# State-space skip and residual on TensorE, a split last mixture block and a new mixture order

### Which function is being tuned?

```python
x = x + 0.5 * ffn(layernorm(x))                 # FFN0: silu(x W1) * (x W3), Hadamard, W2
x = x + state_space(layernorm(x))               # MAMBA
x = x + 0.5 * ffn(layernorm(x))                 # FFN1
x = x + 0.5 * moe(layernorm(x))                 # MOE0: 8 experts, top 2, one shared
x = x + attention(layernorm(x))                 # ATTN: 16 heads, causal, ALiBi
x = x + 0.5 * moe(layernorm(x))                 # MOE1

# the part of state_space that the change touches (16 states, 512 channels)
h_t = dA_t * h_{t-1} + dBx_t
y = einsum('bles,bls->ble', h, C) + xc * D      # xc * D is the skip term
out = (y * silu(z)) @ W_out.T

# the weights of the mixture
scores = sigmoid(x @ gate_w.T); top2 = top_k(scores, 2)
w = 2.5 * top2 / (sum(top2) + 1e-20)
```

### What does the change do?

In the state-space stage GpSimd builds four diagonal matrices of D once; TensorE opens each pair of sums with `diag(D) @ xc` in place of a zero product, and ScalarE copies the finished sums out. The first sequence's output banks are opened with `x` itself, so the residual is a copy on ScalarE. Behind the last step VectorE does half of the last product with C and multiplies the last sums by the gate straight from PSUM, and TensorE does both last sums ahead of the four output products. In the mixture stages the scores go to tokens between the two products of block 0, the order of the first blocks on ScalarE and VectorE changes, one small operation of the weights goes, and the last block runs in two halves of 256 tokens. The late head's transposes move from block 4 to 5, its projections from 5 to 6, its casts from 6 to 7; the early head's casts from block 2 to 4. The last output is stored in two parts.

```diff
+SUMS_OUT_AT, RESIDUAL_AT = DS + 3, 7
+LATE_NORM_AT, LATE_HEAD_AT, EARLY_CAST_AT = 4, 6, 4
 # TensorE
             def late_head(self, p, point):
-                if p == 4:
+                if p == LATE_NORM_AT + 1:
                     pe.wait_ge(S[MOE0]["prod"], HEAD + MM + SECOND_MIXED + 1)
                     self.norm_transpose(2 * ATTN + 1, point)
-                if p in (5, 6, 7):
-                    i = 2 * (p - 5) + point
+                if LATE_HEAD_AT <= p < LATE_HEAD_AT + 3:
+                    i = 2 * (p - LATE_HEAD_AT) + point
                     self.head_projection(0, i, LATE_BANKS[i], i)
...
                             self.input_product(bank(p % 2), w1h, m * P, P, UP_COLS, b)
+                            if p == 0:
+                                scores_to_tokens()
                             self.input_product(bank(2 + p % 2), w3h, m * P, P, UP_COLS, b).then_inc(s["up"], 1)
...
             def open_state_output(self, b):
                 for j in range(2):
-                    nc.tensor.matmul(bank(MAMBA_OUT[b][j]), ident_b[:, :], zero_b[:, :], start=True, stop=False)
+                    if b:
+                        nc.tensor.matmul(bank(MAMBA_OUT[b][j]), ident_b[:, :], zero_b[:, :], start=True, stop=False)
+                    else:
+                        nc.tensor.matmul(bank(MAMBA_OUT[b][j]), ident[:, :], x_tok[:, 2 * j * D:2 * (j + 1) * D],
+                                         start=True, stop=False)
...
-                def open_sums():
+                def open_sums(half):
+                    pe.wait_ge(skip_ready, 1)
                     for j in range(2):
-                        nc.tensor.matmul(bank(SUM_BANKS[j]), ident_b[:, :], zero_b[:, :],
-                                         start=True, stop=False)
+                        c = 2 * half + j
+                        nc.tensor.matmul(bank(SUM_BANKS[j]), skip[c], xc_of[b][c], start=True, stop=False)
...
                     pe.wait_ge(s["scan"], HEAD + 2 * (base + STEPS))
+                    add_state(STEPS - 2)
+                    pe.wait_ge(s["hc_last"], 1)
+                    add_state(STEPS - 1)
                     self.open_state_output(1)
-                    add_state(STEPS - 2)
-                    self.mamba_output(1, 0)
-                    add_state(STEPS - 1)
-                    self.mamba_output(1, 1)
-                    pieces(LOOPED, PIECES - 2)
-                    self.mamba_output(1, 2)
-                    self.mamba_output(1, 3)
-                    pieces(PIECES - 2, PIECES)
+                    for c in range(EC):
+                        self.mamba_output(1, c)
+                    pieces(LOOPED, PIECES)
                     self.idle_products(B_BANK, TAIL_PRODUCTS[0])
 # ScalarE
+                def sums_out(half, of=b):
+                    act.wait_ge(s["ys"], HEAD + of * STEPS + (half + 1) * DS)
+                    nc.scalar.activation(xc_of[of][2 * half], bank(SUM_BANKS[0]), ACT.Copy).then_inc(s["yr"], 1)
+                    for i, r in enumerate(HALF_ROWS):
+                        last = nc.scalar.activation(xc_of[of][2 * half + 1][r, :], bank(SUM_BANKS[1])[HALF_ROWS[1 - i], :],
+                                                    ACT.Copy)
+                    last.then_inc(s["yr"], 1)
...
                     step(t)
+                    if b == 1 and t == 1:
+                        sums_out(1, 0)
+                    if t == SUMS_OUT_AT:
+                        sums_out(0)
+                    if b == 1 and t == RESIDUAL_AT:
+                        act.wait_ge(down_done, 2 * MAMBA + 1)
+                        for h in range(2):
+                            last = nc.scalar.activation(x_tok[:, 2 * h * D:2 * (h + 1) * D], bank(MAMBA_OUT[0][h]), ACT.Copy)
+                        last.then_inc(resid_done, 1)
 # VectorE, state space
                     if b == 1 and t == 6:
-                        self.residual(2 * MAMBA, 0, 1.0, MAMBA_OUT[0])
+                        dve.wait_ge(resid_done, HEAD + 2 * MAMBA + 1)
...
-                    if t == DS + 2:
-                        add_skip(0)
                     times_b(t)
-                    if b == 1 and t == 0:
-                        add_skip(1, 0)
                     scan(t)
 # VectorE, mixture
-                self.times_gate(s, b, MM, 0, rows(0)).then_inc(s["prod"], 1)
-                self.route_weights(s, b, lambda: self.low(s, b, MM, 0, rows(0)), first_blocks)
+                self.route_weights(s, b, first_product, second_product)
...
-                    if p == 4 and late:
-                        self.norm(0, 2 * ATTN + 1)
+                    if late and p == LATE_NORM_AT:
+                        self.norm_statistics(0)
+                    if late and p == LATE_NORM_AT + 1:
+                        self.norm_scale(0, 2 * ATTN + 1)
...
+            def last_products(self, s, st, b):      # the last block's multiplications, in two halves
+                g = [gated[:, at + h * 2 * P:at + (h + 1) * 2 * P] for h in range(2)]
+                dve.wait_ge(L["silu"], n)
+                nc.vector.tensor_tensor(g[0], g[0], bank(2 + p % 2)[:, 0:2 * P], ALU.mult).then_inc(L["mixed"], 1)
...
 # the last store
+            store(0, 0, TC)
+            sp.wait_ge(L["res"], 1)
+            store(1, 0, 2)
+            sp.wait_ge(resid_done, HEAD + turn(MOE1, 1) + 1)
+            store(1, 2, TC)
 # GpSimd, ahead of the state-space passes
+            for c in range(EC):
+                d = c_D[:, c:c + 1].broadcast_to([P, 64])
+                for i, r in enumerate(HALF_ROWS):
+                    last = nc.gpsimd.tensor_tensor(skip[c][:, r], ident[:, HALF_ROWS[i ^ c % 2]], d, ALU.mult)
+            last.then_inc(skip_ready, 1)
```

More of the change, by code:

```diff
@@ L275, in build @@
         decay = [decays[:, i * 2 * T:(i + 1) * 2 * T] for i in range(D_SLOTS)]
+        skip = [skips[:, c * P:(c + 1) * P] for c in range(EC)]
         homes = [[t[:, c * T:(c + 1) * T] for c in range(EC)] for t in (xc, delta)]
@@ L572, in open_output, with down_chunk @@
                     nc.tensor.matmul(bank(5 + j), ident_b[:, :], zero_b[:, :], start=True, stop=False)
-            def down_chunk(self, s, b, count, p, rows, w2, at):
-                self.pe.wait_ge(s["hid"], HEAD + b * count + p + 1)
+            def down_chunk(self, s, b, count, p, rows, w2, at, halved=0, final=False):
+                if not halved:
+                    self.pe.wait_ge(s["hid"], HEAD + b * count + p + 1)
                 hi, lo = ring[p % RING]
                 for tc in range(TC):
+                    if halved and tc == 0:
+                        self.pe.wait_ge(L["hid"], halved)
+                    if halved and tc == 2:
+                        if final:
+                            last.then_inc(L["down"], 1)
+                        self.pe.wait_ge(s["hid"], HEAD + b * count + p + 1)
                     t = slice(tc * P, (tc + 1) * P)
@@ L736, in moe, with scores_to_tokens @@
                 score.then_inc(s["score"], 1)
+                def scores_to_tokens():
+                    pe.wait_ge(s["sig"], b + 1)
+                    for tc in range(TC):
+                        last = nc.tensor.matmul(bank(7)[:, tc * NE:(tc + 1) * NE],
+                                                sigT[0:NE, tc * P:(tc + 1) * P], ident[0:NE, 0:NE],
+                                                start=True, stop=True)
+                    last.then_inc(s["sigt"], 1)
                 def broadcast_weight(p, m):
@@ L768, in moe @@
                         self.head_values(1, p, 4, 5 + p)
[L769 to L775, removed]
                     if p == 2:
@@ L1246, in high, with last_gate, last_high @@
                     .then_inc(s["high"], 1)
+            def last_gate(self, s, st, b):
+                act, p = self.act, MM - 1
+                act.wait_ge(s["up"], (b + 1) * MM)
+                act.wait_ge(s["hid"], HEAD + b * MM + p - 1)
+                for h, done in enumerate((L["silu"], s["silu"])):
+                    c = slice(h * 2 * P, (h + 1) * 2 * P)
+                    nc.scalar.activation(gated[:, p % 2 * T + c.start:p % 2 * T + c.stop], bank(p % 2)[:, c], ACT.Silu)\
+                        .then_inc(done, 1)
+            def last_high(self, s, st, b):
+                act, p = self.act, MM - 1
+                act.wait_ge(s["used"], HEAD + b * (MM - 1) + p - RING + 1)
+                for h, (sm, count, done) in enumerate(((L["prod"], last_of(st, b), L["high"]),
+                                                       (s["prod"], HEAD + (b + 1) * MM, s["high"]))):
+                    act.wait_ge(sm, count)
+                    c = slice(h * 2 * P, (h + 1) * 2 * P)
+                    nc.scalar.activation(ring[p % RING][0][:, c], gated[:, p % 2 * T + c.start:p % 2 * T + c.stop],
+                                         ACT.Copy).then_inc(done, 1)
             def side_silu(self, b, i):
@@ L1372, in moe @@
                     self.head_values(1, 0, 4)
```

(41 more changed lines are left out.)

134 lines of the change are left out of this document (88 added, 46 removed).

### What did one profiled run look like?

How to read it: one execution, slowest core, us unless ns; L and a number is a source line. 1 busy time by engine, 2 the same in 40 slices (tenths; PEclk the granted TensorE clock), 3 DMA queues, 4 the chain that set the end, 5 groups by cost and what they waited for, 6 DMA issues and landing times.

```text
span 818.1 us, 10856 instructions
## 1 busy us (share of the span) xinstructions
PE 716.4 (88%) x4042; PEld 490.4 (60%) x4079; DVE 554.9 (68%) x966; ACT 396.8 (49%) x575; POOL 240.7 (29%) x182
## 2 busy tenths in 40 slices
PE   4899998875887798899998998996889998798997
PEld 3587564441334255557877876884547786435886
DVE  4544589999979999984457456358754646943543
ACT  3454597666465686742233243451476532274321
POOL 0000058776437577860996000001000000000000
PEclk9999999996699799999999999999899999999999
DMA  9300022212112222217001000043000242000000
GB/s 281 128 2 0 1 67 78 78 65 65 57 36 65 65 68 63 86 44 238 2 1 22 1 1 0 14 107 103 13 1 1 59 116 59 2 28 1 1 1 26
DMA packets 30593, 41.78 MB, mean 51 GB/s; under 512 B 3753, under 2 KB 19955, under 8 KB 30515
## 3 DMA queue, kind: packets, MB, share of 16 engines
q1 hardware_dynamic: 29290, 40.91, 16.6%
q10 hardware_dynamic: 1252, 0.19, 0.2%
HBM read 36.73 MB, written 4.26 MB: 50 GB/s over the span
## 4 chain that ended last, share of the span: by engine, by line
PE 54%; DVE 18%; issue 14%; ACT 6%; DMA 4%; SPq 2%; POOL 1%; DVEq 0%; ACTq 0%
PE PS L490 32%; DVE PS L1953 5%; PE PS L590 3%; DVE shared L1961 3%; PE PS L1070 3%; PE PS L1053 3%; PE PS L844 2%; ACT shared L1546 2%; PE PS L448 1%; PE PS L862 1%; DVE route L2006 1%; DMA scratch_k<-shared 1%; PE PS L824 1%; SPq L2218 1%; DMA shared<-in_L_ffn_W_dram 1%
## 5 line engine op out<-in xcount | busy, mean ns | idle before, releaser
L2264 POOL TENSOR_TENSOR shared<-shared,route 128x1024 f32<-128x1024 f32 x64 | 151.3, 2366 | 82.1 <-DVE shared L1961 75.3
L490 PE MATMUL PS<-xnT,weights_r 128*128 128x256 f32 (+1 forms) x732 | 150.7, 355 | 1.7 <-issue 1.5
L1961 DVE TENSOR_TENSOR_SCAN shared<-shared,PS 128x512 f32<-128x512 f32 x128 | 148.7, 1202 | 1.6 <-ACT shared L1490 1.4
L490 PE MATMUL PS<-xnT,work_r 128*128 128x512 f32 (+1 forms) x596 | 148.9, 398 | 0.2 <-DVE gated L1726 0.2
L490 PEld LDWEIGHTS PS<-xnT,weights_r 128*128 128x128 f32 x732 | 116.2, 196 | 50.1 <-issue 35.4
L490 PEld LDWEIGHTS PS<-xnT,work_r 128*128 128x128 f32 (+1 forms) x596 | 109.5, 188 | 24.1 <-DVE gated L1726 0.4
L1490 ACT ACTIVATE shared<-shared,cols 128x512 f32<-128x512 f32 x128 | 85.8, 715 | 31.5 <-DVE shared L1961 31.0
L1726 DVE TENSOR_TENSOR gated<-gated,PS 128x512 f32<-128x512 f32 (+1 forms) x52 | 35.6, 686 | 89.7 <-ACT gated L1238 89.6
L490 PE MATMUL PS<-weights_r,work_r 128*128 128x256 f32 (+1 forms) x624 | 92.3, 298 | 4.4 <-DVE work_r L1733 3.1
L490 PEld LDWEIGHTS PS<-weights_r,work_r 128*128 128x128 f32 (+1 forms) x624 | 81.9, 192 | 7.0 <-DVE work_r L1733 3.2
L1953 DVE TENSOR_TENSOR PS<-shared,PS 128x512 f32<-128x512 f32 x128 | 81.3, 680 | 3.1 <-PE PS L914 2.6
(11 more groups left out here) (219 smaller groups left out, 1044.5 us busy)
## 6 DMA issues: line engine op xcount, KB each, us to landing
route<-scratch_c SPq DMA_DIRECT2D x64, 256.0 KB, 3.1
shared<-in_L_ffn_W_dram SPq DMA_DIRECT2D x3, 1024.0 KB, 8.7
scratch_k<-shared SPq DMA_DIRECT2D x12, 128.0 KB
scratch_q<-shared SPq DMA_DIRECT2D x12, 128.0 KB
shared<-scratch_k SPq DMA_DIRECT2D x8, 192.0 KB
shared<-scratch_q SPq DMA_DIRECT2D x8, 192.0 KB
mamba_w<-in_L_ffn_w_dram SPq DMA_DIRECT2D x2, 704.0 KB, 5.4
beside<-in_L_ffn_w_dram SPq DMA_DIRECT2D x2, 704.0 KB, 7.8
```

Of the source, the lines that this page charges most:

```text
L490: last = nc.tensor.matmul(o, lhs[l], rhs[r], start=(start and i == 0), stop=(stop and i == 2))
L1961: v.tensor_tensor_scan(hst[:, (t % 2 * 2 + j) * T:(t % 2 * 2 + j + 1) * T], decay[t % D_SLOTS][:, j * T:(j + 1) * T], products[:, j * T:(j ...
L2264: nc.gpsimd.tensor_tensor(hc[:, u * 2 * T:(u + 1) * 2 * T].rearrange("p (c t) -> p c t", c=2), hst[:, (t % 2) * 2 * T:(t % 2 + 1) * 2 * T] ...
```

### What were the times without the change?

| what | value |
|---|---|
| median of 3 runs | 818.63 us |
| the profiled execution, its own time | 819.9 us |
| its span in the profile | 818.1 us |
| TensorE products | 716.4 us busy, 88% |
| VectorE | 554.9 us busy, 68% |
| ScalarE | 396.8 us busy, 49% |
| GpSimd | 240.7 us busy, 29% |
| chain that ended last | TensorE 54%, VectorE 18%, issue 14%, ScalarE 6%, DMA 4% |
| the residual in the second state-space pass (L1717, two halves, at 263.66) | 1.26 us |
| three f32 products of 128x512 in a row (L869, at 233.99) | 2.83 us |
| idle TensorE before the third mixture stage's block 1 output (at 647.38) | 0.95 us |
| last add of the kernel to the end of the span (813.44 to 818.1) | 4.7 us |

### Did it help?

The edit saved 1.7% of the run time.

With the change the kernel takes 804.91 us (median of 4 runs, 803.78 to 806.36) against 818.79 us for the kernel before beside it: a ratio of 0.9828, 95% interval 0.9803 to 0.9852, or 13.9 us less. The profiled execution took 805.94 us and has a span of 804.1 us, against a span of 818.1 us before. The four runs fall into two pairs, near 803.8 and near 806.1 us. The profiled one is of the upper pair, and no profile of the lower pair was kept, so the cause is open.

What follows compares the result with a forecast made beforehand. VectorE was taken to bound the state-space passes, TensorE the mixture stages. Gains of 6.0 + 2.5 + 1.5 + 1.4 - 0.3 = 11.1 us gave 807.5; one us added for unpriced stalls made 808.5, range 804.0 to 813.5.

Steps and rivals of the forecast that it cites:

- VectorE paces the state-space loop: In the two state-space passes: VectorE sets the pace; 8.0 us leave its loop, 2.0 go to new waits, six remain.
- a margin of 1.0 us: For the whole kernel: one us added to the forecast time for stalls that nothing priced.
- The start of the second pass: State space, second pass: GpSimd's gate products wait behind ScalarE's four exponentials and three copies; 1.0 us taken back.
- The openings: State-space loop: TensorE's four openings become f32 products of about 0.85 us, mostly fitting under the 3.4 us step; 1.0 us charged.
- The reordered tail gives nothing: Behind the state-space loop: TensorE has products without a gap, so the new order of the tail gains nothing.
- The first mixture stage, 2.5 us: First mixture stage: 2.0 us from an earlier routing chain, 0.5 from the gap ahead of the scores and the split last block.
- its 2.0 us: First mixture stage: scores taken to tokens between two products start the routing chain about 1.3 us earlier, worth 2.0 us.
- The gap of 3.76 us in the second stage counts for nothing: Second mixture stage, before the late norm's transposes: the gap goes, but attention waits for a chain from the casts; no gain.
- The charge of 0.7 for the later casts: Second mixture stage: casts move one block (4.45 us) later; 0.7 us charged, less 0.4 at its start, so 0.3.
- The third stage, 1.5 us: Third mixture stage: a loss of 0.95 us and two short gaps go, 1.5 us gained.
- the fourth, 1.4 us: Fourth mixture stage: 1.4 us gained, with its store in two parts.
- The way in which it could have been slower: Steps 1 and 18 hold the broadcast back 2 us each, casts cost 4.45 us: about 820.5 us; chance of slower 0.03.

### Why was the prediction right, and where its terms were off?

The forecast was 808.5 us with a range of 804.0 to 813.5; 804.91 us was measured. It came out inside because its two claims on the bound held: VectorE paces the state-space loop, and TensorE the mixture stages. It lies near the low end because the terms of the third and fourth stage were too small, a margin of 1.0 us was not needed, and 1.2 us of the profile's gain fell by luck into stretches that the forecast had at nothing.

**VectorE paces the state-space loop.** The forecast took 8.0 us of VectorE work (three skip additions and a residual) out of the loop, charged 2.0 for new waits, half of it for the start of the second pass and half for TensorE's f32 products that open the sums, and expected 6.0. The profiles show 6.4 us between the first and the last scan. This is the main cause of the gain: with the state-space part alone put back the kernel took 812.36 us, 7.5 more, and its loop was 7.1 us longer. The charges were right in sum and wrong in place. The start of the second pass, charged 1.0, cost 0.1: between the passes 2.13 of the 2.25 us of one skip addition came back. The openings cost more. After the change scan 20 of the second pass comes 4.53 us behind scan 19 in place of 3.42, since TensorE, waiting in order for ScalarE's copies and then opening the sums in f32 (1.98 us), sends the next broadcast late. With the feed-forward pieces put ahead of the openings the step is 3.42 us again.

**The reordered tail gives nothing.** Right: 0.3 us in the profiles. TensorE's work there fills the time; the halves of the norm are ready at about 368.5 us and its transposes start at 369.59, behind idle products. With 3 of these in place of 8, as one of three edits, that stretch was 1.0 us shorter.

**The first mixture stage, 2.5 us.** 2.8 us were measured, and the step held: scores sent to tokens earlier start the routing chain 1.3 us earlier. The chain's end came 1.5 us earlier and with it the wait of 1.39 us went; a second wait fell from 0.83 to 0.29 us, and the split last block is worth 0.3. What the order is worth is less certain than its 2.0 us. With it undone, alone or with the order inside all blocks, the chain started 1.6 us later, but it took 9.7 us in place of 10.3, and the stage lost 0.7. The chain's length was in no term. It depends on how GpSimd's halving of weights meets it: beside GpSimd, casts and two-input operations of 128x32 on VectorE took up to 0.75 us before the change and 0.77 after it, in place of 0.18 to 0.19. The kernel before with GpSimd held in that time had a chain of 8.0 us in place of 10.5 and lost both waits, 2.0 us in the stage. So the order and the meeting of the two engines act on the same wait, and no run parts them fully.

**The gap of 3.76 us in the second stage counts for nothing, because the casts move a block later.** Right, and the least obvious step. With only the late head in its old place the gap was back and the late scores came within 0.2 us of where they had been; 805.93 us, no difference that can be measured. TensorE's wait for the loads took up the rest: 8.80 us with the change, 3.49 us with the gap. The charge of 0.7 for the later casts was sized well: their first store went out 0.5 us later, and 0.8 and 0.3 us of new waits stand in front of the transposes. The late scores came 1.0 us later, but the way of stores and loads between differs by up to 3 us from profile to profile. With the head one block earlier and no gap the first store went out 4.7 us earlier, and the late scores came 3.1 us earlier in one kernel and 6.1 in another, which also had the feed-forward pieces ahead of the openings and fewer idle products.

**The third stage, 1.5 us, and the fourth, 1.4 us, were too small.** They measured 2.2 and 2.2 (2.5 at the end, less 0.3 at the start). The third's are 1.0 us for the early casts moved from block 2 to 4 (with them back at block 2 a wait of 0.95 us returned) and 0.7 for the split last block; 0.5 stays without a run. In the fourth, the halves and the two stores are worth 2.0 us: TensorE's last product ends 0.7 us earlier, and the adds and stores behind it take 1.3 less, since the first half's add starts before that product ends. With the last block whole everywhere the kernel took 809.87 us.

**What no term had.** The first attention took 1.5 us less: from the late scores to the output projections TensorE's mean clock was 0.96 after and 0.89 before. The second took 0.8 us more, at 0.89 after and 0.91 before, and 0.5 us fell ahead of the first scan. This is luck, and the traces show it: with an edit that acts only behind the first attention (the early head's casts back at block 2) that stage had 0.89 again and took 1.6 us longer, and with the last block whole the second attention had 0.96 and took 2.2 us less. What places the stretch at the lower clock was not found.

**The way in which it could have been slower** (a broadcast held back by 2 us behind the copies at steps 1 and 18, and the later casts costing their full 4.45 us) was real in its first half. In three profiles the broadcast came 1.1 us late at one step. In four others a stretch at 1.2 GHz fell on that step: the openings took up to 3.68 us, VectorE waited 3.42 us for the broadcast, and scan 20 came up to 6.97 us behind scan 19. The casts never cost their full block, because the gap of 3.76 us went at the same time. The price of about 820.5 us does not follow from its terms: 2 us twice and 4.45 on top of 808.5 make 817.0, and only 2 us at each of the four openings come near it, with 821.0.

### What carries over to other kernels?

Follow a gap on the busiest engine to the next thing that engine waits for: 3.76 us taken out of TensorE came back as a longer wait for loads that start at a cast, and moving the casts one block earlier sent them off 4.7 us sooner, which removing the gap had not. When work leaves the pacing engine for one that has slack, look at where it stands in that engine's queue: two f32 openings put ahead of the broadcast cost 1.1 us of the 2.25 they had freed, up to 3.5 us where the clock was low, and in another place nothing. Before reordering a chain that takes 10.5 us in one stage and 7.0 in another, ask which engine is beside it. And before reading a difference of 2 us in one profile, look for a kernel with the same code in that stretch: here such stretches differed by 1.6 us.

### What did the runs show of the hardware?

A VectorE cast of 128x32 took 0.18 us alone and up to 0.75 us beside GpSimd's tensor operations; an operation of 0.19 us took 0.55. An operation that reads PSUM, the gate's product of 128x512, took 0.68 us in both.

Two f32 products of 128x128 by 128x512 (four records) took 1.98 us at the granted clock of 1.00 and 3.68 us at 0.54.

TensorE's clock falls to its lower level (1.2 of 2.4 GHz) around the waits for loads: the mean was 0.64 from 552 to 562 us with the change, inside the wait of 8.80 us, and 0.96 behind it, where the kernel before waited 2.63 us and had 0.89 behind it. It was also low behind the idle stretch of 3.76 us in the second mixture stage, 0.61 from 495 to 503 us with the late head in its old place. The Trainium skill (TensorE: Matmul & The Clock Gate, "What's actually happening") says that the same kernel can show different counts of matmuls at the lower clock, by the phase of the gate when the kernel starts. No run here shows the phase. That the same code had 0.96 in one profile and 0.89 in another fits with it.

A store of the late head's casts to DRAM took 8.4 us from issue to landing, right behind twelve loads and four stores, in the kernel before and with the change alike; the store at the same place of the first group, with 4.6 us to the two ahead of it, took 2.6 us. No run here tells why.
